# A state-space and expert block: the twelfth product dx·B moves from TensorE and VectorE to GpSimd, the carry copy from GpSimd to ScalarE

### Which function is being tuned?

```python
xz = (rmsnorm(layernorm(x)) * g) @ W_in.T            # x: 4 x 1024 x 128
xc = silu(conv(x_s) + conv_b)                        # 256 channels
B_coef, C_coef, log_dt = split(xc @ W_x.T)           # 16, 16 and 1 columns
dt = softplus(log_dt @ W_dt.T + b_dt)
h  = exp(dt * A) * h + dt * B_coef * xc              # scan over time, 16 states per channel
y  = (sum over states of h * C_coef + xc * D) * silu(z)
x  = x + layernorm(residual + y @ W_out.T)
x  = x + layernorm(x + the one of 9 expert MLPs picked by argmax of the scores)
```

### What does the change do?

For the twelfth unit of every chunk PE no longer spreads B and DVE no longer multiplies. The sync engine stores that row of B in DRAM and loads it back spread over 128 partitions (`b_one`); POOL, at the head of its pieces behind its eighth unit, multiplies `dx` by it into the slot of `h` that the unit's scan then works in place. ACT writes the unit's decays into the two PSUM banks that are free there, behind the decays of the thirteenth unit. The carry copy goes from POOL to ACT, at the head of ACT's unit that is two further on; what overwrites a slot of `h` in POOL or DVE waits for that copy too.

```diff
+PUS = (11,)
 # PLAN["pool"], behind unit 7:
-                ["c1_x1", "hm_1"],
+                ["pool_bu0", "c1_x1", "hm_1"],
 # PLAN["sync"], behind unit 4:
-                ["c2_out"],
+                ["c2_out", "b_load0"],
+        def wait_carry(eng, n, u):
+            before = n * NS + u - RING
+            if before >= 0:
+                k, w = divmod(before, NS)
+                eng.wait_ge(s["carry_kept"], (k + 1) // 2 * NS + (w + 1 if k % 2 == 0 else 0))
...
+            def b_load(k):
+                def piece_(n, par):
+                    sp_.wait_ge(s["b_stored"], 16 * len(PUS) * (n + 1))
+                    wait(sp_, "pool_bu", n, k)
+                    sp_.dma_start(b_one[:, :], b_row[par, k:k + 1].broadcast_to([128, T])).then_inc(s["b_loaded"], 16)
...
+            def pool_bu(k):
+                u = PUS[k]
+                def piece_(n, par):
+                    pool.wait_ge(s["b_loaded"], 16 * (len(PUS) * n + k + 1))
+                    wait(pool, "a_dx", n)
+                    wait_unit(pool, "prod_ready", n, u - RING)
+                    wait_carry(pool, n, u)
+                    nc.gpsimd.tensor_tensor(h[:, u % RING, :, :], dx[:, par, :, :],
+                                            b_one[:, :].unsqueeze(1).broadcast_to([128, HALVES, T]), ALU.mult)\
+                        .then_inc(s["pool_bu"], 1)
...
 # POOL, unit
-                last = nc.gpsimd.tensor_tensor(prod[:, u % RING, :, :], h[:, u % RING, :, :], cbc, ALU.mult)
-                if par == 0:
-                    last = nc.gpsimd.tensor_copy(carry[:, u, :], h[:, u % RING, :, T - 1])
-                last.then_inc(s["prod_ready"], 1)
+                nc.gpsimd.tensor_tensor(prod[:, u % RING, :, :], h[:, u % RING, :, :], cbc, ALU.mult)\
+                    .then_inc(s["prod_ready"], 1)
...
+            def keep_carry(n, u):
+                wait_unit(act, "scanned", n, u, HALVES)
+                nc.scalar.activation(carry[:, u, :], h[:, u % RING, :, T - 1], ACT.Copy).then_inc(s["carry_kept"], 1)
...
 # ACT, decays
+                    if u in PUS:
+                        wait_unit(act, "scanned", n, u - (B_BANKS, 1)[i], HALVES, (HALVES, 1)[i])
+                        dst = (b_ps[u % B_BANKS], bu_ps)[i][:, :]
 # ACT, unit
+                k, w = n + (u + AHEAD - RING) // NS, (u + AHEAD - RING) % NS
+                if 0 <= k < CHUNKS and k % 2 == 0:
+                    keep_carry(k, w)
                 m, v = n + (u + AHEAD) // NS, (u + AHEAD) % NS
-                if 0 <= m < CHUNKS:
+                if 0 <= m < CHUNKS and v not in PUS:
                     decays(m, m % 2, v)
+                if 0 <= m < CHUNKS and v - 1 in PUS:
+                    decays(m, m % 2, v - 1)
...
 # DVE, unit
+                    if u in PUS:
+                        break
...
+                    place = h[:, u % RING, i, :]
+                    kept, added = ((b, bu_ps)[i][:, :], place) if u in PUS else (decay[:, u % RING, i, :], bu[i][:, :])
+                    nc.vector.tensor_tensor_scan(place, kept, added, start, ALU.mult, ALU.add).then_inc(s["scanned"], 1)
```

More of the change, by code:

```diff
@@ L122, in build @@
         coef = sb("coef", [ROWS, T])
+        b_one = sb("b_one", [128, T])
+        b_row = nc.dram_tensor("b_row", (2, len(PUS), T), F32, kind="Internal").ap()
         c_rows = nc.dram_tensor("c_rows", (2, NS, T), F32, kind="Internal").ap()
@@ L177, in build @@
             a_stats a_mv a_rstd a_xr a_tr a_xT a_zx a_zxc a_silu a_zs a_wx a_coef a_hi a_rem1 a_mid a_S a_ld a_dt a_dx diag_ready
-            b_ready bu_ready decay_ready c_stored c_loaded0 c_loaded1 c_loaded2 c_loaded3 scanned prod_ready y_added y_skip yg_ready
+            b_ready bu_ready decay_ready c_stored b_stored pool_bu b_loaded c_loaded0 c_loaded1 c_loaded2 c_loaded3 scanned carry_kept prod_ready y_added y_skip yg_ready
             c1_xs c1_wout c1_stats c1_mv c1_rs c1_n c1_x1 c1_xstats c1_xmv c1_xrs c1_xf c1_tr c1_xfT
@@ L188, in build @@
         PER = dict(a_rstd=3, a_zx=2 * HALVES, a_zxc=HALVES, a_zs=HALVES, a_dt=HALVES, a_dx=HALVES,
-                   b_ready=NS, bu_ready=NS * HALVES, decay_ready=NS * HALVES,
+                   pool_bu=len(PUS), b_ready=NS - len(PUS), bu_ready=(NS - len(PUS)) * HALVES, decay_ready=NS * HALVES,
                    scanned=NS * HALVES, prod_ready=NS, y_added=NS,
@@ L206, in wait_unit, with spread_before, wait_b, wait_bu @@
                 eng.wait_ge(s[name], value)
+        def spread_before(u):
+            return u - sum(v < u for v in PUS)
+        def wait_b(eng, n, u):
+            eng.wait_ge(s["b_ready"], n * (NS - len(PUS)) + spread_before(u) + 1)
+        def wait_bu(eng, n, u, k):
+            eng.wait_ge(s["bu_ready"], (n * (NS - len(PUS)) + spread_before(u)) * HALVES + k)
+        def wait_decay(eng, n, u, k):
+            turn = u + 1 if u in PUS else u - 1 if u - 1 in PUS else u
+            eng.wait_ge(s["decay_ready"], (n * NS + turn) * HALVES + k)
+        def wait_carry(eng, n, u):
[3 more added lines that the diff above has]
+                eng.wait_ge(s["carry_kept"], (k + 1) // 2 * NS + (w + 1 if k % 2 == 0 else 0))
         def twait(eng, name, count):
@@ L325, in build @@
                     "c2_zstats@4", "", "", ""],
[L326 to L329, removed]
[4 rows of a table added]
         }
@@ L385, in stage_of @@
                 return "a0"
-            if name in ("c_load3", "c_load4", "c_load5", "c_load6", "c_load7", "skip"):
+            if name in ("c_load3", "c_load4", "c_load5", "c_load6", "c_load7", "skip") or name[:6] in ("b_load", "pool_b"):
                 return "b"
@@ L520, in c_store @@
                 sp_.dma_start(c_rows[par], coef[NS:2 * NS, :]).then_inc(s["c_stored"], 16)
+                for k, u in enumerate(PUS):
+                    sp_.dma_start(b_row[par, k:k + 1], coef[u:u + 1, :]).then_inc(s["b_stored"], 16)
+            def b_load(k):
[3 more added lines that the diff above has]
+                    sp_.dma_start(b_one[:, :], b_row[par, k:k + 1].broadcast_to([128, T])).then_inc(s["b_loaded"], 16)
+                return piece_
             def c_load(k):
@@ L531, in _ @@
             pieces = {f"c_load{k}": c_load(k) for k in range(NS // CU)}
+            pieces.update({f"b_load{k}": b_load(k) for k in range(len(PUS))})
             def t_store(j):
@@ L653, in unit @@
                 cbc = csb[:, group % C_RING, u % CU, :].unsqueeze(1).broadcast_to([128, HALVES, T])
-                last = nc.gpsimd.tensor_tensor(prod[:, u % RING, :, :], h[:, u % RING, :, :], cbc, ALU.mult)
-                if par == 0:
-                    last = nc.gpsimd.tensor_copy(carry[:, u, :], h[:, u % RING, :, T - 1])
-                last.then_inc(s["prod_ready"], 1)
-            pieces = {"a_rstd": a_rstd, "rem1": rem1_, "S": S_, "dx": dx_,
+                nc.gpsimd.tensor_tensor(prod[:, u % RING, :, :], h[:, u % RING, :, :], cbc, ALU.mult)\
+                    .then_inc(s["prod_ready"], 1)
+            pieces = {"a_rstd": a_rstd, **{f"pool_bu{k}": pool_bu(k) for k in range(len(PUS))}, "rem1": rem1_, "S": S_, "dx": dx_,
                       "c1_rs": root("c1_mv", "c1_rs", "c1_n", 1), "c1_x1": c1_x1, "c1_xrs": root("c1_xmv", "c1_xrs", "c1_xf", 2),
@@ L775, in coef_ @@
                     act.wait_ge(s["c_stored"], 16 * n)
+                    act.wait_ge(s["b_stored"], 16 * len(PUS) * n)
                 wait(act, "a_rem1", n - 1)
@@ L843, in masks @@
                 return piece_
+            def keep_carry(n, u):
+                wait_unit(act, "scanned", n, u, HALVES)
+                nc.scalar.activation(carry[:, u, :], h[:, u % RING, :, T - 1], ACT.Copy).then_inc(s["carry_kept"], 1)
             def decays(n, par, u):
                 place = u % RING
-                wait_unit(act, "scanned", n, u - RING, HALVES)
+                if u not in PUS:
+                    wait_unit(act, "scanned", n, u - RING, HALVES)
                 if n == 0 and u == 0:
@@ L853, in decays @@
                         wait(act, "a_dt", n, i + 1)
-                    nc.scalar.activation(decay[:, place, i, :], dt[:, par, i, :], ACT.Exp,
-                                         scale=nega[:, i, u:u + 1]).then_inc(s["decay_ready"], 1)
+                    if u in PUS:
+                        wait_unit(act, "scanned", n, u - (B_BANKS, 1)[i], HALVES, (HALVES, 1)[i])
+                        dst = (b_ps[u % B_BANKS], bu_ps)[i][:, :]
+                    else:
+                        dst = decay[:, place, i, :]
+                    nc.scalar.activation(dst, dt[:, par, i, :], ACT.Exp, scale=nega[:, i, u:u + 1])\
+                        .then_inc(s["decay_ready"], 1)
             def unit(n, u, in_b):
+                k, w = n + (u + AHEAD - RING) // NS, (u + AHEAD - RING) % NS
+                if 0 <= k < CHUNKS and k % 2 == 0:
+                    keep_carry(k, w)
                 m, v = n + (u + AHEAD) // NS, (u + AHEAD) % NS
-                if 0 <= m < CHUNKS:
+                if 0 <= m < CHUNKS and v not in PUS:
```

(22 more changed lines are left out.)

### Where does the old version spend its time?

One profiled execution on the slowest core, in us unless ns is written; L12 is line 12 of the kernel. 1 busy time (PEld: TensorE's weight loads), 2 busy tenths in 40 slices (PEclk: granted clock), 3 DMA queues, 4 the chain that ended last, 5 costly groups with the idle time before them and its releaser, 6 DMA issues.

```text
span 577.4 us, 6481 instructions
## 1 busy us (share of the span) xinstructions
PE 498.6 (86%) x1555; PEld 240.2 (42%) x1555; DVE 546.2 (95%) x1004; ACT 375.4 (65%) x663; POOL 470.0 (81%) x446
## 2 busy tenths in 40 slices
PE   4889679867887999889997999989997999888892
PEld 3334224323343445354443545354444544344661
DVE  6599999999999999989999999999999999999686
ACT  2977763778458655947677846957676756561573
POOL 6187886798689968799898999899898997978543
PEclk9989999999999999979999999989997999799997
DMA  4251231123212322122221131212222222100001
GB/s 98 56 188 53 99 119 70 42 75 110 74 73 75 105 78 67 43 73 76 74 92 56 59 111 49 84 67 91 74 91 75 64 97 68 65 1 0 20 18 38
DMA packets 27589, 41.43 MB, mean 72 GB/s; under 512 B 5718, under 2 KB 19232, under 8 KB 27552
## 3 DMA queue, kind: packets, MB, share of 16 engines
q1 hardware_dynamic: 26752, 40.75, 21.5%
q10 hardware_dynamic: 800, 0.27, 0.2%
HBM read 38.65 MB, written 2.36 MB: 71 GB/s over the span
## 4 chain that ended last, share of the span: by engine, by line
PE 38%; DVE 20%; issue 17%; ACT 14%; POOL 8%; DMA 1%; DVEq 0%; ACTq 0%; POOLq 0%
PE y_ps L1470 14%; DVE h L1120 11%; PE w_ps L1337 7%; ACT decay L854 5%; DVE bu_ps L1112 4%; POOL prod L654 3%; PE w_ps L1402 2%; PE w_ps L1423 2%; PE w_ps L1451 2%; PE b_ps L1461 2%; POOL hm L641 2%; PE y_ps L1395 1%; DVE st L1026 1%; ACT L854 1%; PE w_ps L1379 1%
## 5 line engine op out<-in xcount | busy, mean ns | idle before, releaser
L654 POOL TENSOR_TENSOR prod<-h,csb 128x1024 f32<-128x1024 f32 x128 | 301.6, 2358 | 45.0 <-issue 29.3
L1470 PE MATMUL y_ps<-prod,ident 128*128 128x512 f32 x512 | 248.4, 611 | 2.1 <-DVE yg L1057 1.1
L854 ACT ACTIVATE decay<-dt,nega 128x512 f32<-128x512 f32 x256 | 168.1, 715 | 9.1 <-DVE h L1120 8.8
L1470 PEld LDWEIGHTS y_ps<-prod,ident 128*128 128x128 f32 x512 | 100.6, 197 | 90.2 <-issue 82.5
L1112 DVE TENSOR_TENSOR bu_ps<-b_ps,dx 128x512 f32<-128x512 f32 x128 | 86.5, 676 | 2.7 <-PE b_ps L1461 2.1
L1112 DVE TENSOR_TENSOR b_ps<-b_ps,dx 128x512 f32<-128x512 f32 x128 | 88.0, 688 | 0.3 <-POOL dx L598 0.3
L1120 DVE TENSOR_TENSOR_SCAN h<-decay,carry,bu_ps 128x512 f32<-128x512 f32 x64 | 81.3, 1271 | 0.0
L1120 DVE TENSOR_TENSOR_SCAN h<-decay,carry,b_ps 128x512 f32<-128x512 f32 x64 | 80.3, 1254 | 0.0
L1120 DVE TENSOR_TENSOR_SCAN h<-decay,bu_ps 128x512 f32<-128x512 f32 x64 | 77.4, 1210 | 0.1
L1461 PE MATMUL b_ps<-S,sel 99*128 99x512 bf16 x126 | 50.1, 398 | 30.6 <-DVE h L1120 29.0
L1120 DVE TENSOR_TENSOR_SCAN h<-decay,b_ps 128x512 f32<-128x512 f32 x64 | 76.4, 1194 | 0.0
(11 more groups left out here) (222 smaller groups left out, 672.2 us busy)
## 6 DMA issues: line engine op xcount, KB each, us to landing
csb<-c_rows SPq DMA_DIRECT2D x64, 512.0 KB, 3.6
xa<-in_L_attn_x_dram SPq DMA_DIRECT2D x8, 256.0 KB, 5.0
xres<-in_L_attn_x_dram SPq DMA_DIRECT2D x8, 256.0 KB, 4.7
out_dram<-ob SPq DMA_DIRECT2D x6, 256.0 KB, 2.5
out_dram<-ob SPq DMA_DIRECT2D x4, 128.0 KB, 1.8
win_n<-in_L_attn_W_in_dram ACTq DMA_DIRECT2D x1, 256.0 KB, 4.2
c_rows<-coef SPq DMA_DIRECT2D x8, 32.0 KB, 1.6
w<-in_L_ffn_W_dram SPq DMA_DIRECT2D x3, 48.0 KB
```

Source lines behind the costliest of these rows:

```text
L654: last = nc.gpsimd.tensor_tensor(prod[:, u % RING, :, :], h[:, u % RING, :, :], cbc, ALU.mult)
L854: nc.scalar.activation(decay[:, place, i, :], dt[:, par, i, :], ACT.Exp, scale=nega[:, i, u:u + 1]).then_inc(s["decay_ready"], 1)
L1470: last = nc.tensor.matmul(y_ps[i][:, :], ident[:, :], prod[:, u % RING, i, :], start=(u == 0), stop=(u == NS - 1))
```

### How fast was the old version?

| | |
|---|---|
| time, median of 3 | 580.1 us (577.86 to 581.06) |
| the profiled execution: its own time, its span | 579.15 us, 577.4 us |
| busy: DVE | 546.2 us (95%) |
| busy: PE | 498.6 us (86%) |
| busy: POOL | 470.0 us (81%) |
| busy: ACT | 375.4 us (65%) |

### Did it help?

The kernel now needs 1.8% more time.

The changed kernel takes 590.5 us (median of 4; before 579.1 us, also of 4). The ratio is 1.0184, 95% interval 1.0141 to 1.0226: slower by 1.8%. The two profiled executions have spans of 577.4 and 590.2 us, 12.8 us apart.

A forecast was written before the change was run, and what follows sets the result against it. VectorE was taken to bound the kernel, busy 546.2 of 577.4 us; new stalls of 5 + 5 + 3 us less 5 us of lasting saving gave 8 us more, 588 us, 8 times in 10 between 573 and 597 us.

The forecast's parts named there:

- The main step: Third, fifth and seventh chunks: POOL's product waits for ACT's carry copy, delaying x1 and VectorE's statistics; 5 + 5 + 3 us.
- In the other chunks x1 is not late for VectorE: Chunks that keep no carry: POOL's idle time ahead of x1, 3.09 us in the fourth, can hold the 2.35 us product.
- The saving, 11 us from 16 x 0.68 or so: VectorE loses two multiplies a chunk, 0.68 + 0.69 us; 8 x 1.37 = 11 us in all.
- That some 5 us of the saving is lost again: Experts' sums behind the thirteenth unit, three chunks: 1.37 us each turns into waiting; 4 x 1.37 = 5 us lasts.
- The way to the other side: ACT copies early enough or slack absorbs the stall: 11 us come off whole, 569 us; faster by over 0.5%: 0.22.

### Why was the prediction right, and where a step was off?

The forecast was 588 us, slower; measured were 590.5 us.

**The main step held: POOL's new product waits for ACT's copy of the carry, and x1 and VectorE's statistics wait behind it.** This is the main cause of the measured slowdown. The forecast put 5 + 5 + 3 = 13 us on three chunks; the trace after shows 13.4 us (5.34, 4.98 and 3.04). That it is the copy's place in ACT's queue, and neither the product nor the copy by itself, is shown by runs: with the eighth unit's copy two places earlier in that queue (and the seventh's one place), and nothing else changed, the kernel took 579.4 us, as much as before the change (ratio 0.9988, interval 0.9969 to 1.0008), and VectorE waited 0.2 us for x1; one place earlier gave 584.1 us and 5.1 us. With the product on POOL and the copy left there too, the kernel took 580.9 us; with the copy on ACT and no product on POOL, 579.5 us.

**In the other chunks x1 is not late for VectorE: right, but the reason holds only in part.** VectorE waited for x1 only in the three chunks named. The forecast reasoned that POOL's idle time ahead of x1 holds the 2.35 us, from the fourth chunk's 3.09 us. In the sixth that idle time was 2.18 us, in the second 0.58 us, and in the eighth none; in these two x1 had been ready 2.7 and 3.9 us before VectorE's statistics started, and that slack took up the product.

**The saving, 11 us from 16 x 0.68 or so, was sized too large.** VectorE's busy time fell by 7.9 us. The durations of two neighbouring multiplies overlap: in the timeline before, one starts 0.58 us behind the other and the scan 0.60 us behind that, so a unit without them is 1.18 us shorter and eight are 9.4 us. The trace before, the twelfth unit of the fifth chunk:

```profile
312.07 0.68 DVE L1112 TENSOR_TENSOR bu_ps<-b_ps,dx 128x512 f32<-128x512 f32 x1
...
312.65 0.69 DVE L1112 TENSOR_TENSOR b_ps<-b_ps,dx 128x512 f32<-128x512 f32 x1
...
313.25 1.21 DVE L1120 TENSOR_TENSOR_SCAN h<-decay,bu_ps 128x512 f32<-128x512 f32 x1
```

The sum should have been taken from starts, not from durations. Why the busy time fell by 1.5 us less than this was not looked into. This is the term of the sum that missed in size: 3 us too much saving, most of what lies between the 8 us more that were forecast and the 11.4 us measured.

**That some 5 us of the saving is lost again: near in amount, at another place, and in part by luck.** The forecast had the saving lost in three chunks, at the experts' sums behind the thirteenth unit, yet subtracted only 4 x 1.37 = 5 us as lasting, where eight chunks less three are five. VectorE's wait for those sums fell (2.6 to 1.1 us). What grew is its wait one step ahead in PE's queue, for the spread of B: 2.1 us in 3 waits before, 9.1 us in 8 after, of which the thirteenth unit has 1.6 us in two chunks and 7.1 us in four. PE makes the first experts' sums ahead of that spread, and they wait for POOL's last masked product, so the spread comes no sooner when VectorE does. So the two waits took 5.5 us net, 4.0 of them at the thirteenth unit, and by this account some 2.4 of the 7.9 us lasted: 13.4 + 5.5 - 7.9 = 11 us, where the medians differ by 11.4 (the two profiled spans by 12.8, of which 1.8 are small waits). With the copy early enough and PE's sums moved behind the spread, the kernel took 575.7 us; the kernel before, with the sums moved alike, 578.3 us. So the saved multiplies were worth 2.5 us at the most that was tried.

**The way to the other side, 569 us if ACT copied early enough, was wrong in its amount.** With the copy early enough the time was 579.4 us: the wait goes, but of the 8.4 us that VectorE worked less, 5.0 us turned into waits for PE at the thirteenth unit of four chunks, 1.1 to 1.5 us in each, and 2.8 us into a longer wait for PE's scores at the end, where TensorE's granted clock was 0.83 against 1.00.

### What carries over to other kernels?

A tiny instruction that moves to another engine takes over the place in that engine's queue: what waits for it waits for all that stands ahead of it, here 3.8 to 5.7 us for a copy of 0.2 us. Put the copy where its source is ready and not where the old guard happened to be, and before placing a waiting instruction at the head of a queue, look at what stands behind it and who wants that at once. And when the busiest engine is relieved by some microseconds a stage, look in the same stage for the next wait on another engine's chain; take the saving from starts, not durations.

### What did the runs show of the hardware?

TensorE's granted clock has a share in VectorE's wait for the spread of B. Stretches of the fifth chunk after (us; busy and count by engine; granted clock; DMA share; GB/s):

```profile
312.70:321.50 8.80, 0.00 (x0) 0.00 (x0) 5.79 (x14) 3.47 (x7) 8.80 (x7) 0.73 0.18 61
321.60:324.20 2.60, 2.60 (x12) 2.60 (x13) 1.01 (x1) 0.75 (x2) 2.45 (x3) 0.50 0.00 0
324.30:327.60 3.30, 3.30 (x6) 1.52 (x5) 2.65 (x4) 1.74 (x6) 3.14 (x4) 0.58 0.44 159
327.60:330.90 3.30, 3.30 (x19) 2.20 (x18) 2.56 (x8) 1.23 (x2) 3.30 (x3) 1.00 0.01 2
```

PE ran nothing for 8.8 us, and the twelve matmuls behind that ran at 0.50 of the full 2.4 GHz, that is 1.2 GHz, and took 2.93 us; the next twelve, at full clock, took 1.50 us. By these rows some 1.4 us of VectorE's 2.35 us wait at the thirteenth unit are an estimate of what the slower clock cost; no run tried this apart. In the kernel before, PE had run nothing for 3.4 us at this place and the same twelve took 1.72 us at a granted clock of 0.89, so the difference between the two kernels is 1.2 us; in its fourth chunk, behind 3.3 us without work, they took 2.93 us there too. The Trainium skill (TensorE: Matmul & The Clock Gate, Part 1: The HAM clock gate) says that the gate sets the clock by how busy the array has been recently; the rows agree, with 0.50 behind 8.8 us in which PE ran nothing.

The same work at the end of the kernel met different clocks. With the copy two places earlier, PE's granted clock in the 20 us up to the end of VectorE's wait for PE's scores was 0.83, and in the kernel before, in the 17 us up to the same point, 1.00. Twelve matmuls there took 2.77 us against 1.58, and the six behind them 2.77 against 1.46: 2.5 us of the 2.8 us by which that wait is longer. PE had idled for 1.09 us shortly before in both. Each kernel has one trace, so whether this clock comes with the change is not shown.

The copy on ACT costs 198 ns for two elements a partition, 185 ns on POOL, and it stands between Exp activations without one more table load: 16 loads at the decays' line in both kernels. The Trainium skill (ScalarE: Activation LUTs, Table sets: the hidden batching unit) says that cheap functions such as copy are in every table set; these counts agree.

The scan took about as long with its decays in PSUM and its addend in place in SBUF as with PSUM and SBUF the other way round: 1198 ns for both halves against 1194 and 1210 without a carry, 1258 and 1264 against 1255 and 1271 with one.
